# One transformer layer on one core: the second half (output projection, norms, FFN) reordered, x1 turned by DMA instead of by TensorE

## The chip, the cores and the metric

One core of a Trainium2 chip runs the whole program. The metric is the device time in microseconds (us); lower is better. PE is TensorE, DVE is VectorE, ACT is ScalarE, POOL is GpSimd, SP is the engine that issues the DMAs. One execution of each kernel was also recorded by the hardware profiler; its rows are quoted below.

## What is computed

The input x has 2 x 1024 rows of 256 numbers (float32).

```python
x = _layernorm(x + attn(x))          # 16 heads of 16, rotary embedding, softmax, Wo and bias
x = _layernorm(x + ffn(x))
# ffn(x):
gate, up = split(x @ ternary_quant(w_gate_up).T)      # 256 -> 1024 and 1024
h  = silu(gate) * up
hn = h * rsqrt(mean(h*h) + eps)                       # rms_norm over 1024
return hn @ ternary_quant(w_proj).T                   # 1024 -> 256
```

## The kernel before

The kernel is written engine by engine: each engine has its own list of instructions, and semaphores tie the lists together. An engine takes its list strictly in order, so whatever stands behind a waiting instruction waits with it.

**First half.** 16 pairs of heads are worked off in 16 steps and one more half step (step 16): scores, exponentials, probabilities times values. Its last step already starts the second half: the weights are turned, the first tiles are projected (lines 652 to 674). The last product of probabilities and values (`values(PAIRS, ...)`, line 677) lies in PSUM bank 6, and ACT copies it out (`copy_out`, line 733), SP then moves it to its place and its row sums to `rsum` (lines 396 and 397).

**Second half.** 16 tiles t = 0 to 15 of 128 rows. `tiles` (line 314) calls `one(t)` on each engine's list for t = 0 to 18, and in one call different stages of several tiles are worked on. For one tile the stages are:

- `normalize(t)` (DVE, L898): attention output times the reciprocal of its row sum. Tiles 0 to 7 need the first three blocks of reciprocals, tiles 8 to 15 also the fourth, which is inverted late (`invert_sums(B * KT - 1)`, L887), stored (L403) and loaded back spread out, 512 KB (L408).
- `project_out` (PE, L581, float32) into PSUM bank 5; DVE adds the residual into the buffer `y` (L960) and takes statistics (L962, L965); POOL makes the inverse deviation (L1100, L1102).
- x1: DVE normalizes into `resid` (L918), splits it into a high and a low float16 part (L926, L933). PE turns the four 128x128 pieces (`turn_x1`, L574) into bank 7, ACT copies them to SBUF (L766; DVE for the first two tiles, L904).
- `gate_up` (PE, L593): four chunks of 512 columns, 16 matmuls, into banks 0 to 3. Chunks 0 and 1 (gate) may be overwritten when silu of the tile before is done, chunks 2 and 3 (up) when its product is done.
- silu (ACT, L754), product (DVE, L940, counted in `hid_done`), squares and their sum (ACT, L771), inverse root (POOL, L1105, L1108).
- high half (ACT, L759) and low half (DVE, L951) of the scaled hidden rows; SP turns each by a DMA transpose (`turn_h`, L454), 128x1024 float16 at a time. The last two tiles (`BY_DMA = NT - 2`) are turned by PE (L610) and copied by ACT (L749) and DVE (L946).
- `down` (PE, L625), 16 matmuls into the other half of bank 7; DVE adds x1 (L914), statistics (L922, L930), POOL the inverse deviation (L1095, L1097), DVE the result (L956), SP stores it (L462).

In `one(t)` PE does `gate_up(t)`, `turn_x1(t + 1)`, `project_out(t + 2)`, the down projection of t - 2. DVE interleaves the second norm of t - 3 with the first norm of t + 1, so that an instruction rarely stands right behind the one whose result it takes; then come product(t), low half(t - 1), result(t - 3), residual(t + 2), `normalize(t + 3)`. SP does `turn_h(t)` for both halves and the store two tiles behind. The order is written by hand; only semaphores hold instructions back.

Of the kernel before, what the change touches and what calls it, by code (L numbers as in the profile page):

```python
# [70 lines left out]
BY_DMA = NT - 2  # L71
# [5 lines left out]
def layer(nc, x, x_t, w_qk, b_qk, w_v, b_v, w_o, b_o, w_gu, w_p, tables, eye, scratch, rden_scratch, out):  # L77
    with ExitStack() as ctx:
# [83 lines left out]
        y = [later(D, F32) for _ in range(2)]  # L162
# [73 lines left out]
        hT_sb = [sem("hT_high_sb"), sem("hT_low_sb")]  # L236
        hT_landed = [[sem(f"hT_{name}_landed{u}") for u in range(2)] for name in ("high", "low")]
# [76 lines left out]
        def tiles(eng, one):  # L314

            for t in range(NT + 3):
                one(t, t % 2, (t - 3) // 2)

        def late(t):

            return isinstance(t, int) and t >= NT - 1
# [8 lines left out]
        def _(sp):  # L332
# [67 lines left out]
            def spread_reciprocals(first, last):  # L400

                sp.wait_ge(rinv_ready, last)
                sp.dma_start(rden_scratch[first:last].rearrange("b p n -> p b n"), rinv[:, first:last]  # L403
                             ).then_inc(rinv_stored, 16)
                sp.wait_ge(rinv_stored, 32 if last == B * KT else 16)
                for n in range(first, last):
                    src = rden_scratch[n].rearrange("(h a) n -> h (a n)", h=BH).rearrange("h (o t) -> h o t", o=1)
                    sp.dma_start(rden.rearrange("p k (b t) -> p (k b) t", b=B)[:, n], src.to_broadcast([BH, HD, S])  # L408
                                 ).then_inc(rden_loaded, 16)

# [15 lines left out]
            def step(i, k, at):  # L426
# [17 lines left out]
                if isinstance(i, int) and i == LOOP_STEPS + 1:  # L444
                    spread_reciprocals(0, B * KT - 1)

            steps(sp, step)
            spread_reciprocals(B * KT - 1, B * KT)

            def turn_h(t, a):  # L450

                sp.wait_ge((hh_done, hl_done)[a], t + 1)
                ge(sp, down, t - 1)
                sp.dma_start_transpose(hT[t % 2][:, a], hhl[t % 2][:, a]).then_inc(hT_landed[a][t % 2], 16)  # L454

            for t in range(-2, NT):
                if t + 2 < BY_DMA:
                    for a in range(2):
                        turn_h(t + 2, a)
                if t >= 0:  # L460
                    sp.wait_ge(zo_done, t + 1)
                    sp.dma_start(out[t * P:(t + 1) * P, :], zo[t % 2]).then_inc(out_stored[t % 2], 16)  # L462
# [5 lines left out]
        def _(pe):  # L468
# [108 lines left out]
            def project_out(t, u):  # L577
                pe.wait_ge(aT_done, t + 1)
                ge(pe, y_done, t)
                for kt in range(KT):  # L580
                    mm = pe.matmul(op, aT[u][:, kt, :], wo[:, kt, :], start=(kt == 0), stop=(kt == KT - 1))  # L581
                mm.then_inc(o_proj, 1)

            def gate_up(t, u, c):

                if c == 0:
                    pe.wait_ge(x1T_sb, t + 1)
# [12 lines left out]
            def one(t, u, r):  # L600
                begun = isinstance(t, int) and t == 0
# [3 lines left out]
                if exists(t - 2, NT) and t - 2 >= BY_DMA:  # L605
                    for a in range(2):
                        ge(pe, hT_sb[a], t - 2 - BY_DMA)
                        pe.wait_ge((hh_done, hl_done)[a], t - 1)
                        for f in range(FT):
                            tr = pe.transpose(hTp[a][:, f * P:(f + 1) * P], hhl[u][:, a, f * P:(f + 1) * P], eyeh[:])  # L610
                        tr.then_inc(hT_ready, 1)
                if exists(t + 1, NT) and not begun:
                    turn_x1(t + 1, 1 - u)
                if exists(t + 2, NT) and not begun:
                    project_out(t + 2, u)
                if exists(t - 2, NT):
                    pe.wait_ge(x1T_sb, t + 2 if exists(t + 1, NT) else NT)
                    ge(pe, z_done, t - 2)
                    for a in range(2):
                        if t - 2 < BY_DMA:  # L620
                            pe.wait_ge(hT_landed[a][u], 16 * ((t - 2) // 2 + 1))
                        else:
                            pe.wait_ge(hT_sb[a], t - 1 - BY_DMA)
                        for f in range(FT):
                            mm = pe.matmul(dp, hT[u][:, a, f, :], wpT[:, f, :],  # L625
                                           start=(a == 0 and f == 0), stop=(a == 1 and f == FT - 1))
                    mm.then_inc(down, 1)

            def step(i, k, at):
                for s in range(ST if exists(i) else HALF):  # L630
# [28 lines left out]
                    if isinstance(i, int) and i == PAIRS - 1:  # L659
# [4 lines left out]
                        if s in (4, 5):  # L664
                            project_out(s - 4, s - 4)
                        if s == 6:
                            turn_x1(0, 0)
                    if not exists(i):
# [4 lines left out]
                        if s == 2:  # L673
                            project_out(2, 0)
# [4 lines left out]
            pe.wait_ge(o_ready, 2 * PAIRS)  # L679
            tiles(pe, one)  # L680
# [3 lines left out]
        def _(act):  # L684
# [57 lines left out]
            def one(t, u, r):  # L742
                nu = 1 - u

                def copy_hT(a):
                    if exists(t - 2, NT) and t - 2 >= BY_DMA:
                        act.wait_ge(hT_ready, 2 * (t - 2 - BY_DMA) + (a + 1))
                        ge(act, down, t - 3)
                        act.activation(hT[u][:, a].rearrange("p f t -> p (f t)"), hTp[a], ACT.Copy).then_inc(hT_sb[a], 1)  # L749

                if exists(t, NT):
                    act.wait_ge(gate, t + 1)
                    ge(act, hid_done, t)
                    act.activation(silu, gu[:, 0:F], ACT.Silu).then_inc(silu_done, 1)  # L754
# [5 lines left out]
                copy_hT(0)  # L760
                if not late(t):
                    copy_hT(1)
                if exists(t + 1, NT) and t != 0:
                    act.wait_ge(x1T_ready, t + 2)
                    ge(act, up, t)
                    act.activation(x1T[nu].rearrange("p a k t -> p (a k t)"), x1Tp, ACT.Copy).then_inc(x1T_sb, 1)  # L766
# [25 lines left out]
            steps(act, step)  # L792
            copy_out(PAIRS - 1, 1)
            tiles(act, one)


        @block.vector
        def _(dve):
# [90 lines left out]
            def normalize(t, u):  # L889

                if isinstance(t, int):
                    pairs = PAIRS - BUFS if t < 6 else PAIRS
# [13 lines left out]
            def one(t, u, r):  # L906
                T, nu = t + 2, 1 - u
                begun = isinstance(t, int) and t == 0
                if isinstance(t, int) and t == -2:
                    normalize(0, 0)  # L910

                if exists(t - 3, NT):
                    dve.wait_ge(down, t - 2)
                    dve.tensor_tensor(z[nu], dp, row(resid, t - 3), ALU.add).then_inc(z_done, 1)  # L914
                if exists(t + 1, NT):
                    x1 = row(resid, t + 1)
                    dve.wait_ge(rs1_done, t + 2)
# [263 lines left out]
```

## Time and profile before

| | |
|---|---|
| median of 3 runs | 567.76 us (567.37 to 568.33) |
| profiled execution, its own time | 567.78 us |
| span of that execution, first to last instruction | 566.0 us |
| mean granted clock of PE | 0.988 |
| PE busy | 535.5 us (95%) |
| DVE busy | 472.3 us (83%) |
| ACT busy | 398.5 us (70%) |
| POOL busy | 210.1 us (37%) |
| chain that ended last | PE 78%, DVE 12%, issue 4%, ACT 2%, POOL 2%, DMA 1% |

A share of busy time is a mean over stages: the first half fills most of the span, and what concerns this change is the stretch from about 444 us on. In a timeline row the first number is the start from the span's beginning, the second the length; "[0.42 <-POOL rs L1102]" says that the engine had been idle for 0.42 us and what ended it. PE rows are modelled at their ends, so the distance from start to start is the better reading there.

### The profile page before, as it was taken

Reading aid. Unit: us, or ns where it says so; the run is one execution under the profiler, and the core shown is the slowest. Engines: PE = TensorE matmul, PEld = TensorE weight load, DVE = VectorE, ACT = ScalarE, POOL = GpSimd, SP = SyncE. Lnnn points to the kernel's source line nnn. Section 1 sums busy time; section 2 is a strip of 40 time slices with the busy share of each in tenths; the row PEclk is TensorE's granted clock in tenths of the full one; section 3 lists DMA queues with packets and bytes.
Section 4 is the critical chain, followed back from the end, with each engine's and each line's share of the span. In section 5 each row is a group of like instructions: output and inputs, shape, how many; then the busy total and the mean of one; then the engine's idle time right before and its main releaser. Section 6 shows DMA issues by size and latency. Waiting matters only on the chain.

```text
span 566.0 us, 8983 instructions
## 1 busy us (share of the span) xinstructions
PE 535.5 (95%) x2932; PEld 207.1 (37%) x2932; DVE 472.3 (83%) x858; ACT 398.5 (70%) x713; POOL 210.1 (37%) x406
## 2 busy tenths in 40 slices
PE   8975999999999999999999999999999979999985
PEld 3343522332233332333333333333242345566653
DVE  4997999898988989989889898898854288888873
ACT  6444646878888788787887887878778555555551
POOL 0666601253333542434325333321351033443331
PEclk9997999999999999999999999999999999999997
DMA  8969604302203123022130330302200084555630
GB/s 284 358 155 247 154 17 152 65 7 62 62 11 62 27 42 67 7 62 51 23 62 7 61 65 10 62 7 69 66 7 7 10 115 93 94 94 100 107 84 28
DMA packets 55214, 43.31 MB, mean 77 GB/s; under 512 B 35072, under 2 KB 48768, under 8 KB 55168
## 3 DMA queue, kind: packets, MB, share of 16 engines
q1 hardware_dynamic: 55168, 42.75, 32.8%
q8 instruction: 23, 0.38, 0.3%
q14 instruction: 23, 0.19, 0.1%
HBM read 24.45 MB, written 8.52 MB: 58 GB/s over the span
## 4 chain that ended last, share of the span: by engine, by line
PE 78%; DVE 12%; issue 4%; ACT 2%; POOL 2%; DMA 1%; DVEq 0%; POOLq 0%; ACTq 0%
PE psum L534 23%; PE psum L520 22%; PE psum L505 20%; PE psum L593 5%; PE psum L625 3%; PE psum L491 2%; DVE mx L845 2%; DVE resid L825 2%; DVE probs L825 1%; DVE probs L951 1%; PE psum L581 1%; DMA probs<-probs 1%; POOL rs L1102 1%; PE psum L481 1%; PE psum L472 1%
## 5 line engine op out<-in xcount | busy, mean ns | idle before, releaser
L845 DVE TENSOR_REDUCE mx<-psum 128x1 f32<-128x512 f32 x512 | 320.3, 683 | 36.0 <-PE psum L505 34.0
L778 ACT ACTIVATE probs<-psum 128x512 f32<-128x512 f32 x512 | 273.8, 597 | 74.8 <-PE psum L520 73.4
L505 PE MATMUL psum<-stage 96*128 96x512 bf16 x512 | 192.2, 382 | 7.3 <-DVE mx L845 3.8
L520 PE MATMUL psum<-stage 99*128 99x512 bf16 x512 | 192.4, 382 | 1.6 <-ACT probs L778 1.6
L534 PE MATMUL psum<-probs,vst 128*32 128x512 f32 x1024 | 140.5, 605 | 0.0
L520 PEld LDWEIGHTS psum<-stage 99*128 99x128 bf16 x512 | 49.4, 97 | 149.6 <-ACT probs L778 94.3
L505 PEld LDWEIGHTS psum<-stage 96*128 96x128 bf16 x512 | 49.6, 98 | 70.8 <-DVE mx L845 38.8
L593 PE MATMUL psum<-wT,stage 128*128 128x512 bf16 x256 | 58.2, 379 | 1.2 <-ACT osb L733 0.8
L1068 POOL TENSOR_TENSOR tq<-tsign 128x512 bf16<-128x512 bf16 x12 | 13.9, 1157 | 73.3 <-ACT tsign L788 73.3
L754 ACT ACTIVATE stage<-psum 128x1024 f32<-128x1024 f32 x16 | 16.4, 1022 | 33.0 <-PE psum L593 33.0
L534 PEld LDWEIGHTS psum<-probs,vst 128*32 128x32 f32 x1024 | 20.7, 108 | 45.4 <-ACT probs L778 33.8
L1031 POOL CAST negm<-nm 128x8 bf16<-128x8 f32 x32 | 6.1, 190 | 83.9 <-DVE nm L861 83.9
L625 PE MATMUL psum<-wT,probs 128*128 128x256 bf16 x256 | 32.5, 282 | 4.8 <-ACT probs L749 2.9
L593 PEld LDWEIGHTS psum<-wT,stage 128*128 128x128 f16 x256 | 24.7, 98 | 30.9 <-issue 4.3
L1100 POOL TENSOR_SCALAR ve<-mv 128x1 f32<-128x1 f32 x16 | 6.6, 414 | 78.8 <-DVE mv L965 78.8
L481 PE MATMUL psum<-early,wqk 128*128 128x512 f32 x64 | 28.7, 602 | 3.3 <-DVE probs L825 2.6
L940 DVE TENSOR_TENSOR stage<-stage,psum 128x1024 f32<-128x1024 f32 x16 | 19.5, 1220 | 14.3 <-ACT stage L754 7.5
L625 PEld LDWEIGHTS psum<-wT,probs 128*128 128x128 f16 x256 | 24.6, 101 | 12.4 <-issue 4.7
L759 ACT ACTIVATE probs<-stage,inv 128x1024 f16<-128x1024 f32 x16 | 18.4, 1148 | 6.2 <-POOL inv L1108 6.2
L1049 POOL TENSOR_SCALAR gscale<-gsum 128x8 bf16<-128x8 f32 x12 | 2.8, 236 | 51.8 <-DVE gsum L854 51.8
L771 ACT ACTIVATE stage<-stage 128x1024 bf16<-128x1024 f32 x16 | 16.9, 1056 | 5.5 <-DVE stage L940 5.4
L951 DVE SCALAR_TENSOR_TENSOR probs<-stage,inv,probs 128x1024 f16<-128x1024 f32 x16 | 20.5, 1279 | 0.2 <-ACT probs L759 0.2
(89 smaller groups left out, 519.9 us busy)
## 6 DMA issues: line engine op xcount, KB each, us to landing
stage<-qk_parts SPq DMA_DIRECT2D x32, 192.0 KB, 3.7
stage<-qk_parts SPq DMA_DIRECT2D x32, 128.0 KB, 4.0
qk_parts<-part SPq DMA_DIRECT2D x8, 384.0 KB, 4.9
qk_parts<-wT SPq DMA_DIRECT2D x8, 384.0 KB, 4.8
early<-x_t SPq DMA_DIRECT2D x4, 512.0 KB, 7.8
attn<-w_gu SPq DMA_DIRECT2D x1, 2048.0 KB, 13.0
stage<-qk_parts SPq DMA_DIRECT2D x32, 64.0 KB, 4.0
resid<-x SPq DMA_DIRECT2D x2, 1024.0 KB, 7.0
```

What stands on the lines that cost most here:

```text
L481: mm = pe.matmul(projected[2 * a + e], wqk[:, a, kt, e * P:(e + 1) * P], xT[:, c, kt, :], start=(kt == 0), stop=(kt == KT - 1))
L505: pe.matmul(scores[turn_of(m)], qst[0:KROWS, kk, h, t * P:(t + 1) * P], kst[0:KROWS, kk, h, half * CH:(half + 1) * CH], start=True, stop=T ...
L520: pe.matmul(scoresT[bank_of(i, m)], kst[0:KROWS + MROWS, kk, h, key * P:(key + 1) * P], qst[0:KROWS + MROWS, kk, h, c * CH:(c + 1) * CH], ...
L534: mm = pe.matmul(pv[32 * g:32 * g + 32, :], vst[:, (k + d) % 2, key, h, :], probs[:, (4 * s + g) % 8, :], start=(key == 0), stop=(key == S ...
L593: mm = pe.matmul(gu[:, c * CH:(c + 1) * CH], x1T[u][:, a, kt, :], wguT[:, kt, c * CH:(c + 1) * CH], start=(a == 0 and kt == 0), stop=(a == ...
L625: mm = pe.matmul(dp, hT[u][:, a, f, :], wpT[:, f, :], start=(a == 0 and f == 0), stop=(a == 1 and f == FT - 1))
L759: act.activation(hhl[nu][:, 0], hid[nu], ACT.Copy, scale=inv[:, nu:nu + 1]).then_inc(hh_done, 1)
L778: act.activation(probs[:, m % 8, :], scoresT[bank_of(i, m)], ACT.Exp, scale=SCALE).then_inc(exp_done, 1)
L825: dve.scalar_tensor_tensor(out=rot[m][:, e], in0=by_two(projected[2 * a + e]), scalar=bqk[:, 2 * a + e:2 * a + e + 1], in1=tab[:, :, cols] ...
L845: dve.tensor_reduce(mx[:, h, c // 2, c % 2:c % 2 + 1], scores[turn_of(m)], AX_X, ALU.max).then_inc(sc_used, 1)
L940: dve.tensor_tensor(hid[u], silu, gu[:, F:2 * F], ALU.mult).then_inc(hid_done, 1)
L951: dve.scalar_tensor_tensor(out=hhl[nu][:, 1], in0=hid[nu], scalar=inv[:, nu:nu + 1], in1=hhl[nu][:, 0], op0=ALU.mult, op1=ALU.subtract).th ...
```

## The change

- x1 of tiles 2 to 15 is turned by a DMA transpose that SP issues (128x512 float16, one per tile), in the call `one(t)` for tile t + 2. PE's four transposes and ACT's copy go for these tiles; tiles 0 and 1 stay as they were, and DVE copies them.
- The residual is added in place into `resid`; `y` is gone.
- `project_out` writes to bank 5 (tiles 0 to 2 and the even ones) or bank 4 (odd from 3), the down projection to bank 7 or bank 6 by the tile's parity. PE's wait for the copy out of bank 6 moves from ahead of the second half of `gate_up(0)` to ahead of the down projection of tile 1.
- `project_out` runs one tile further ahead: tile t + 3 in `one(t)`; tile 2 and its residual, the first norm of tile 1 and `normalize` up to tile 3 move into the last steps of the first half. On DVE `one(t)` is now: second residual and statistics (t - 3), [t = 1: `invert_sums`], first norm and split (t + 2), `normalize(t + 4)`, result (t - 3), product(t), low half (t - 1), residual and statistics (t + 3).
- ACT takes silu of tile 0 ahead of the last copy of probabilities times values.
- SP: the fourth block of reciprocals is stored in `one(1)` and loaded in `one(3)`, where it was stored and loaded ahead of the first `turn_h`.
- Only the last tile is turned by PE (`BY_DMA = NT - 1`). PE holds back the down projections of tiles 12 and 13 until after `gate_up(15)`; then come 14 (high), the turning of 15, 14 (low), 15.

```diff
-BY_DMA = NT - 2
+BY_DMA = NT - 1
...
-        hTp = [bank(4).bitcast(F16), bank(6).bitcast(F16)]
-        op = bank(5)[:, 0:D]
-        x1Tp, dp = bank(7).bitcast(F16)[:, 0:2 * D], bank(7)[:, D:2 * D]
+        hTp = [bank(4).bitcast(F16), bank(5).bitcast(F16)]
+        op = [bank(4 if t > 2 and t % 2 else 5)[:, 0:D] for t in range(NT)]
+        x1Tp = bank(7).bitcast(F16)[:, 0:2 * D]
+        dp = [bank(7)[:, 0:D], bank(6)[:, 0:D]]
...
+            def turn_x1(t):
+                sp.wait_ge(x1l_done, t + 1)
+                sp.wait_ge(up, t - 1)
+                sp.dma_start_transpose(x1T[t % 2].rearrange("p a k t -> p (a k) t"), x1hl[t % 2].rearrange("p a n -> p (a n)")
+                                       ).then_inc(x1T_landed[t % 2], 16)
...
+                if i == PAIRS:
+                    turn_x1(2)
                 if last:
                     move_out(*last, 1)
...
+            def one(t, u):
+                if 3 <= t + 2 < NT:
+                    turn_x1(t + 2)
+                if t == 1:
+                    store_reciprocals(B * KT - 1, B * KT)
+                if 0 <= t - 1 < BY_DMA:
+                    for a in range(2):
+                        turn_h(t - 1, a)
+                if t == 3:
+                    load_reciprocals(B * KT - 1, B * KT)
+                if exists(t - 3, NT):
+                    sp.wait_ge(zo_done, t - 2)
+                    sp.dma_start(out[(t - 3) * P:(t - 2) * P, :], zo[1 - u]).then_inc(out_stored[1 - u], 16)
...
+            def one(t, u):
                 if exists(t, NT):
-                    for c in range(F // CH if begun else 0, 2 * F // CH):
+                    for c in range(F // CH if t == 0 else 0, 2 * F // CH):
                         gate_up(t, u, c)
+                if exists(t + 3, NT):
+                    project_out(t + 3)
+                if exists(t - 2, NT - 4):
+                        project_down(t - 2, a)
+                if t == NT - 1:
+                    for n in (NT - 4, NT - 3):
+                        for a in range(2):
+                            project_down(n, a)
+                    project_down(NT - 2, 0)
+                    turn_last(0)
+                    turn_last(1)
+                    project_down(NT - 2, 1)
                     for a in range(2):
+                        project_down(NT - 1, a)
...
-            pe.wait_ge(o_ready, 2 * PAIRS)
...
             steps(act, step)
+            take_silu(0)
             copy_out(PAIRS - 1, 1)
...
+            def one(t, u):
+                if t < NT - 1:
+                    if exists(t - 3, NT):
+                        second_residual(t - 3)
+                    if t == 1:
+                        invert_sums(B * KT - 1)
+                    if exists(t + 2, NT):
+                        layer_norm(t + 2)
+                    if exists(t + 4, NT):
+                        normalize(t + 4, u)
+                    if exists(t - 3, NT):
+                        finish(t - 3)
+                    product(t)
+                    if exists(t - 1, NT):
+                        low_half(t - 1)
+                    if exists(t + 3, NT):
+                        residual(t + 3)
+                if t == NT - 1:
+                    product(t)
+                    low_half(t - 1)
+                    second_residual(t - 3)
+                if t == NT:
+                    second_residual(t - 3)
+                    low_half(t - 1)
+                    finish(t - 4)
+                    finish(t - 3)
+                    dve.wait_ge(hT_ready, 2)
+                    dve.wait_ge(down, NT - 2)
+                    dve.tensor_copy(hT[1 - u][:, 1].rearrange("p f t -> p (f t)"), hTp[1]).then_inc(hT_sb[1], 1)
+                if t > NT:
+                    second_residual(t - 3)
+                    finish(t - 3)
...
+            def one(t, u):                                  # POOL
+                if exists(t - 3, NT) and t != NT - 1:
+                    second_deviation(t - 3)
                 if exists(t, NT):
+                    inverse_norm(t)
+                if exists(t + 3, NT):
+                    deviation(t + 3)
+                if t == NT - 1:
+                    second_deviation(t - 3)
```

`residual` holds L960, L962 and L965 one right behind the other, each waiting for the one before; `second_residual` the same for L914, L922 and L930; `layer_norm` L918, L926 and L933; `finish` is L956, `product` L940, `low_half` L951.

## Rows read from the trace of the kernel before

**Rows 1.** Chain of waits, 446 to 470 us: start, length, what.

```profile
455.61 7.20 DMA probs<-probs
```

**Rows 2.** Timeline of PE, one tile.

```profile
477.95 3.62 PE L593 MATMUL psum<-wT,stage 128*128 128x512 bf16 x16
481.40 0.39 PE L574 MATMUL psum<-eyeh,stage 128*128 128x128 f16 x4
481.63 1.08 PE L581 MATMUL psum<-wo,stage 128*128 128x256 f32 x4
482.55 1.91 PE L625 MATMUL psum<-wT,probs 128*128 128x256 bf16 x16
484.29 3.62 PE L593 MATMUL psum<-wT,stage 128*128 128x512 bf16 x16
```

**Rows 3.** Timeline of DVE, part of one tile.

```profile
488.36 1.22 DVE L940 TENSOR_TENSOR stage<-stage,psum 128x1024 f32<-128x1024 f32 x1
489.50 1.28 DVE L951 SCALAR_TENSOR_TENSOR probs<-stage,inv,probs 128x1024 f16<-128x1024 f32 x1
490.69 0.41 DVE L956 TENSOR_SCALAR stage<-stage,mv,rs 128x256 f32<-128x256 f32 x1
491.02 0.42 DVE L960 TENSOR_TENSOR stage<-psum,resid 128x256 f32<-128x256 f32 x1
491.47 0.43 DVE L962 BATCH_NORM_STATS2 st<-stage 128x6 f32<-128x256 f32 x1
492.00 0.18 DVE L965 BATCH_NORM_AGGREGATE mv<-st 128x2 f32<-128x6 f32 x1
492.20 0.43 DVE L898 TENSOR_TENSOR stage<-attn,early 128x256 f32<-128x256 f32 x1
...
493.38 0.41 DVE L918 TENSOR_SCALAR resid<-stage,mv,rs 128x256 f32<-128x256 f32 x1 [0.42 <-POOL rs L1102]
```

**Rows 4.** Timeline of DVE, the products of tiles 3 and 15.

```profile
468.47 1.22 DVE L940 TENSOR_TENSOR stage<-stage,psum 128x1024 f32<-128x1024 f32 x1 [1.79 <-PE psum L593]
...
547.83 1.22 DVE L940 TENSOR_TENSOR stage<-stage,psum 128x1024 f32<-128x1024 f32 x1 [2.35 <-PE psum L593]
```

**Rows 5.** Timeline of all engines, start of the second half.

```profile
447.06 0.59 ACT L733 ACTIVATE osb<-psum 64x512 f32<-64x512 f32 x1 [1.15 <-PE psum L534]
...
447.80 1.89 PE L593 MATMUL psum<-wT,stage 128*128 128x512 bf16 x8 [0.78 <-ACT osb L733]
...
450.02 1.22 DVE L940 TENSOR_TENSOR stage<-stage,psum 128x1024 f32<-128x1024 f32 x1 [7.53 <-ACT stage L754]
...
453.53 0.41 DVE L918 TENSOR_SCALAR resid<-stage,mv,rs 128x256 f32<-128x256 f32 x1 [0.30 <-POOL rs L1102]
...
454.65 1.21 DVE L940 TENSOR_TENSOR stage<-stage,psum 128x1024 f32<-128x1024 f32 x1
```

**Rows 6.** Timeline of SP, the first three loads of reciprocals.

```profile
388.90 1.89 SPq L408 DMA_DIRECT2D early<-row_sums  x3
```

**Rows 7.** Windows: length, busy time and count of PE, PEld, DVE, ACT, POOL, clock, DMA, GB/s.

```profile
390.00:391.00 1.00, 1.00 (x8) 0.36 (x5) 0.64 (x2) 0.29 (x1) 0.00 (x0) 1.00 0.28 106
...
402.00:403.00 1.00, 1.00 (x6) 0.47 (x5) 0.64 (x2) 0.82 (x2) 0.00 (x0) 1.00 0.43 102
```

**Rows 8.** The line of the DMA transposes: issue in ns, and landing.

```profile
L454 SPq DMA_TRANSPOSE probs<-probs x28: 1231/1244/3510, 455.6 to 543.7; - x28
...
DMA to landing us min/median/max: 3.0/3.1/7.2
```

**Rows 9.** Timeline of all engines, the end.

```profile
551.28 1.15 ACT L759 ACTIVATE probs<-stage,inv 128x1024 f16<-128x1024 f32 x1 [1.05 <-POOL inv L1108]
...
553.48 3.57 PE L625 MATMUL psum<-wT,probs 128*128 128x256 bf16 x16 [2.56 <-ACT probs L749]
...
561.22 0.42 DVE L914 TENSOR_TENSOR stage<-psum,resid 128x256 f32<-128x256 f32 x1 [1.41 <-PE psum L625]
```

**Rows 10.** Windows, the end.

```profile
553.40:557.00 3.60, 3.52 (x18) 2.49 (x19) 0.67 (x2) 0.00 (x0) 0.00 (x0) 0.50 0.11 36
```

More of the change, by code:

```diff
@@ L312, in exists, with tiles @@
             return not isinstance(i, int) or 0 <= i < limit
-        def tiles(eng, one):
+        def tiles(one):
             for t in range(NT + 3):
-                one(t, t % 2, (t - 3) // 2)
-        def late(t):
-            return isinstance(t, int) and t >= NT - 1
+                one(t, t % 2)
         def tile(t):
@@ L444, in step @@
                 if isinstance(i, int) and i == LOOP_STEPS + 1:
-                    spread_reciprocals(0, B * KT - 1)
-            steps(sp, step)
[L448 to L462, printed above, removed]
+                    store_reciprocals(0, B * KT - 1)
+                    load_reciprocals(0, B * KT - 1)
+            def one(t, u):
[11 more added lines that the diff above has]
+                    sp.dma_start(out[(t - 3) * P:(t - 2) * P, :], zo[1 - u]).then_inc(out_stored[1 - u], 16)
+            steps(sp, step)
+            tiles(one)
             for u in range(2):
@@ L678, in _ @@
             pe.wait_ge(exp_done, TILES * PAIRS)
-            pe.wait_ge(o_ready, 2 * PAIRS)
-            tiles(pe, one)
+            tiles(one)
         @block.scalar
@@ L739, in _, with take_silu @@
                 cast_weights(n - 2)
-            def one(t, u, r):
-                nu = 1 - u
[L745 to L754, printed above, removed]
+            def take_silu(t):
+                act.wait_ge(gate, t + 1)
+                ge(act, hid_done, t)
+                act.activation(silu, gu[:, 0:F], ACT.Silu).then_inc(silu_done, 1)
+            def one(t, u):
+                nu = 1 - u
+                if exists(t, NT) and t > 0:
+                    take_silu(t)
                 if exists(t - 1, NT):
@@ L759, in one @@
                     act.activation(hhl[nu][:, 0], hid[nu], ACT.Copy, scale=inv[:, nu:nu + 1]).then_inc(hh_done, 1)
[L760 to L766, printed above, removed]
+                if t == NT:
+                    act.wait_ge(hT_ready, 1)
+                    act.wait_ge(down, NT - 2)
+                    act.activation(hT[nu][:, 0].rearrange("p f t -> p (f t)"), hTp[0], ACT.Copy).then_inc(hT_sb[0], 1)
                 if exists(t, NT):
@@ L991, in step @@
                     dve.wait_ge(res_done, 1)
-                    for t in (-2, -1):
-                        one(t, t % 2, 0)
+                    normalize(0, 0)
+                    normalize(1, 1)
+                    residual(0)
+                    normalize(2, 0)
+                    layer_norm(0)
+                    residual(1)
+                    normalize(3, 1)
+                    copy_x1T(0, 0)
+                    layer_norm(1)
+                    copy_x1T(1, 1)
+                    residual(2)
             steps(dve, step)
-            tiles(dve, one)
+            tiles(one)
         @block.gpsimd
@@ L1127, in step @@
                 if isinstance(i, int) and i == PAIRS - 1:
-                    for t in (-2, -1):
-                        one(t, t % 2, 0)
+                    for t in range(3):
+                        deviation(t)
             steps(pool, step)
-            tiles(pool, one)
+            tiles(one)
 def rope_tables():
```

222 lines of the change are left out of this document (109 added, 113 removed).

## The prediction, made before the changed kernel was run

> **What bounds the kernel now.** I read the chain of waits first. From 447 us on it is no longer the attention's matmuls alone: it runs over PE, DVE and POOL in turn, and once over a DMA of 7.20 us, the first transpose of the hidden rows, for which PE waits at the start [rows 1]. Then I read PE's timeline. From start to start a tile costs 3.45 (gate and up), 0.23 (x1 turned), 0.92 (output projection) and 1.74 (down projection), together 6.34 us [rows 2]. From product(3) to product(15) the twelve tiles took 79.36 us, 6.61 each [rows 4], so PE waits for 0.27 us of a tile. DVE's timeline shows why: it is nearly as full. Start to start its instructions cost 1.14 (product), 1.19 (low half), 0.33 (result), then 0.45, 0.53 and 0.20 (residual, statistics, aggregate, each taking the result of the one before); and it stands 0.42 us in every tile until POOL has made the deviation, 1.38 after the aggregate began [rows 3]. So PE and DVE both bound the stretch, and taking work from PE alone is worth little.
>
> I write P(t) for the start of product(t). All sums are made in the profiled execution: span 566.0, its own time 567.78, so 1.78 lies outside; the median of the runs is 567.76, the same.
>
> **Steady tiles.** PE loses the 0.23 of the turning: 6.11. ACT loses a copy, and it is not the bound. DVE keeps all its instructions, but in another order. The new list is: second residual 1.18 (0.45 + 0.53 + 0.20), first norm 1.12 (start to start over the three, 453.53 to 454.65 [rows 5]), normalize 0.34 (no row of its own; I take it like result), result 0.33, product 1.14, low half 1.19, residual 1.18: 6.48 us. POOL's 1.38 for the first norm now lies behind the second residual (0.20 + 1.18 = 1.38), just hidden; for the result it lies behind first norm and normalize (0.20 + 1.12 + 0.34 = 1.66), hidden. So the wait of 0.42 goes, but three-instruction chains now wait on themselves, and DVE becomes the bound at 6.48 against PE's 6.11. A steady tile gains 0.13, not 0.23 or 0.5.
>
> What is it worth that an instruction waits on the one right before it? Residual to statistics, with such a wait, is 0.45 apart; result to residual, without, 0.33, at equal lengths of 0.41 to 0.43 [rows 3]. I take the rows. The Trainium skill ("VectorE: DVE Perf Modes", section "The DRAIN you can't avoid") says otherwise: eight copies took the same time with a semaphore after each as with one after the last, so the wait costs nothing extra. By that rule DVE's new sum would be about 0.5 lower and PE the bound; the trace speaks against it here.
>
> **Do transposes land in time?** A transpose of a 128x1024 half costs SP 1.24 and lands 3.1 after its issue [rows 8]. x1T is half as large: I take 3.1 for it as well (bounds 3.0 and 7.2, the row's ends), and for SP 0.62 to 1.24. It is issued at about P(t) - 0.6, when the split of t + 2 is done, and PE wants it for gate_up(t + 2) at about P(t) + 6.4: hidden, with 3.9 to spare. The low half of t - 1 is done at P(t) + 1.14 + 1.28 = 2.42, lands at 5.55; then down's second half 0.87, gate and up 3.45 and 0.28 (gate and up of tile 15 end 0.28 before its product) give product(t + 2) at P(t) + 10.15, while two DVE periods are 12.96. So 2.8 are spare there. SP's list per tile is at most 3 x 1.24 and a store: no bound.
>
> **Start.** PE no longer waits 0.78 for the copy out of bank 6, so the up half of tile 0 starts at 447.02 instead of 447.80 [rows 5] and lasts 1.73. ACT has been idle for 1.15 before that copy of 0.59; with silu ahead of both it ends 1.74 earlier than 450.02, at 448.3. DVE was idle for 7.53 before product(0) [rows 5], which covers residual(2), the deviation, the first norm of 2 and normalize(4), 0.98 + 1.38 + 1.12 + 0.34 = 3.8. P(0) = 447.02 + 1.73 + 0.28 = 449.0.
> Then POOL is late twice. The deviation of tile 3 stands in POOL's list behind the inverse root of tile 0, which comes 3.45 after the product [rows 9], plus 1.1: first norm of 3 at 453.55. The inversion of the last sums is placed ahead of it and waits for SP's moves, which now stand behind the first x1T; I expect them at about 453, so they add nothing, or 1 us if they are late. P(1) = 453.55 + 1.12 + 0.34 = 455.0. For tile 4 nothing stands between aggregate and first norm: 455.0 + 1.14 + 1.19 + 0.98 + 1.38 + 1.12 + 0.34 = 461.2 = P(2). P(3) = P(2) + 6.48 = 467.65, against 468.47 [rows 4]. The 7.20 of rows 1 is gone, since the 512 KB load no longer goes ahead of the first transpose, but only 0.8 of it arrives at product(3).
>
> **The load, moved.** normalize(8) on DVE is the first that needs the fourth block of reciprocals. It comes at P(3) + 1.14 + 1.19 + 1.18 + 1.18 + 1.12 = 473.45. SP issues the load only after the low half of tile 2: done at P(3) + 2.42 = 470.07, then 1.24 of issue, so at 471.3. How long does it take? Three such loads, issued from 388.90 [rows 6], moved bytes from about 390.2 to 403.0 [rows 7]: 4.25 each after 1.3 of start. So it lands at about 477.1 with 0.2 for the semaphore, and DVE stands 3.65 us. Bounds: 0, if one load alone goes faster than three in a row, and 5.0, if it takes the 7.2 of a DMA that stood behind such a load. Behind the waiting normalize(8) stand result(1), product(4), low half(3), residual(7); for product(4) PE's up(5) waits. DVE being the bound, nothing makes it up. P(4) = 467.65 + 6.48 + 3.65 = 477.8.
>
> **To the last product.** Seven tiles of 6.48: P(11) = 523.15. Two without normalize, 6.14: P(13) = 535.45. Then residual and first norm are gone, but the result now stands right behind its aggregate: 1.14 + 1.19 + 0.98 + 1.38 + 0.33 = 5.0, P(14) = 540.45. PE holds the downs of 12 and 13 back, so up(15) follows product(14) directly: 1.22 + 1.73 + 0.28, P(15) = 543.7, against 547.83 [rows 4].
>
> **Tail, from P(15).** Before: 566.0 - 547.83 = 18.17. In it PE idles 2.56 and then needs 3.57 for sixteen down matmuls [rows 9] that cost 1.74 elsewhere [rows 2], at a granted clock of 0.50, the lower level [rows 10]. Now: up(15) ends at -0.28, downs 12 and 13 last until 3.2. The transposes of 14 wait for down(12), 1.46, so issue at 1.75 and 3.0, landed at 4.85 and 6.1. down(14) high 4.85 to 5.72; the high half of 15 is there at 3.45 + 1.15 = 4.6 [rows 9], its turning ends at 6.2; the low half comes at 3.48 + 1.18 + 1.28 = 5.95, turned at 6.65; down(14) low until 7.5, beside it the two copies; down(15) until 9.35. But DVE takes second residual(14) at 7.8 and result(14) must wait: 7.8 + 0.98 + 1.38 = 10.15, and only 0.33 later, at 10.5, comes residual(15). From there to the end it was 566.0 - 561.22 = 4.78 [rows 9]. Tail: 15.3. End: 559.0, 7.0 earlier; time 567.78 - 7.0 = 560.8.
>
> **Rivals.**
> 1. No stall at normalize(8): the load lands by 473.5. For it: a load alone may be faster; against: the steady rate in rows 7. 560.8 - 3.65 = 557.1.
> 2. Waits of DVE on itself are free, so PE bounds at 6.11: eight tiles from P(3) to P(11) gain 0.37, 3.0 together: 557.8. This is the skill's rule above at work; against it rows 3.
> 3. PE's clock falls in the tail. PE has 1.65 idle before down(14), against 2.56 in rows 9. The remaining 4.4 of PE work would double; 0.9 of that is hidden behind result(14): 564.3. For it: the idle time is not much shorter. Against: the waits near 455 to 463 left it alone.
> 4. Slower: the third transpose per tile crowds the one DMA queue, and the low half lands late. Spare are 2.8, so from a landing of 5.9 on each us costs 0.5 per tile, over twelve tiles 6 us. At 7.1 the gain is gone; at 8 it is 573. For it: the one transpose that did stand behind other traffic took 7.2 [rows 8]. Against: that was a 512 KB load, four times an x1T, and the median of 28 is 3.1.
> That the turning is not really taken off the path (PE waiting for x1T instead) would need a landing above 7.0 and is part of the fourth.
>
> **Chances.** Forecast 0.49, first rival 0.13, second 0.13, third 0.13, fourth 0.12. About 0.2% either way is what a measurement can tell here; of the fourth, 0.03 ends within that and 0.09 above, and 0.01 each is left for sums of small misses. Faster 0.86, same 0.04, slower 0.10. Likeliest 560.8 (own range 558.5 to 563); range 556.0 to 565.5, which leaves out the first two rivals together and most of the fourth.
>
> **What would show it.** In the new trace: DVE with hardly a gap at 6.4 to 6.5 a tile between products 5 and 11; one DVE wait of 3 to 4 us for a DMA ahead of normalize(8); residual(2) in the gap before product(0); PE idle before down(14) for the transposes, and the last residual held by result(14). Wrong: PE waiting on transposes in every tile, DVE periods of 6.1 or above 6.7, no wait at normalize(8), or a clock of 0.5 in the tail.

## The result, and where the time went

| | before | changed |
|---|---|---|
| median of the runs, us | 567.57 (565.75 to 568.33, 4 runs) | 559.79 (559.58 to 560.77, 4 runs) |
| span of the profiled execution, us | 566.0 | 557.8 |

The ratio is 0.987, 95% interval 0.985 to 0.990: faster by 7.8 us. The forecast was 560.8.

The page of the changed kernel has this for the whole span (busy time, share of the span, instructions):

```profile
PE 527.0 (94%) x2850; PEld 203.0 (36%) x2860; DVE 473.1 (85%) x857; ACT 390.4 (70%) x698; POOL 206.2 (37%) x406
```

Such shares of a whole span don't show what the change did; the products do. P(t) is again the start of product(t) on DVE, and the table cuts the span at four of them, in the profiled executions:

| stretch | before | changed | difference | forecast of the difference |
|---|---|---|---|---|
| start to P(3) | 468.47 | 467.17 | -1.30 | -0.82 |
| P(3) to P(4) | 6.34 | 11.55 | +5.21 | +3.81 |
| P(4) to P(13), nine tiles | 60.03 | 55.73 | -4.30 | -2.38 |
| P(13) to P(15) | 12.99 | 8.16 | -4.83 | -4.74 |
| P(15) to the end | 18.17 | 15.19 | -2.98 | -2.87 |
| sum | | | -8.20 | -7.00 |

So the change gains 13.4 us in four places and pays 5.2 of it back in one. That place is seen in DVE's timeline (start, length, line, operation, out<-in; in brackets the idle time before it and what ended it):

```profile
472.42 0.43 DVE L959 SCALAR_TENSOR_TENSOR stage<-resid,stage 128x256 f16<-128x256 f32 x1
478.06 0.43 DVE L928 TENSOR_TENSOR stage<-attn,early 128x256 f32<-128x256 f32 x1 [5.21 <-DMA early<-row_sums]
478.40 0.41 DVE L979 TENSOR_SCALAR stage<-stage,mv,rs 128x256 f32<-128x256 f32 x1
478.72 1.22 DVE L987 TENSOR_TENSOR stage<-stage,psum 128x1024 f32<-128x1024 f32 x1
```

L928 is normalize(8), which stands 5.21 us until the fourth block of reciprocals is there; product(4) (L987) stands two instructions behind it. SP's timeline has the issue of that load, and what it issued after it on the same queue:

```profile
471.05 0.67 SPq L408 DMA_DIRECT2D early<-row_sums  x1
471.78 0.45 SPq L476 DMA_DIRECT2D out<-stage  x1
473.13 1.23 SPq L421 DMA_TRANSPOSE stage<-stage  x1
474.46 1.29 SPq L415 DMA_TRANSPOSE probs<-probs  x1
```

From issue to use the load took 478.06 - 471.05 = 7.01 us. In the chain of waits of before there was a DMA of 7.20 us as well, on another transfer [rows 1]; in the changed kernel's chain it is this load (start, length, what):

```profile
471.05 6.81 DMA early<-row_sums
```

**The steady tile.** One tile on DVE, which answers to [rows 3]:

```profile
491.22 1.22 DVE L987 TENSOR_TENSOR stage<-stage,psum 128x1024 f32<-128x1024 f32 x1
492.35 1.28 DVE L995 SCALAR_TENSOR_TENSOR probs<-stage,inv,probs 128x1024 f16<-128x1024 f32 x1
493.54 0.42 DVE L940 TENSOR_TENSOR resid<-psum,resid 128x256 f32<-128x256 f32 x1
494.00 0.43 DVE L942 BATCH_NORM_STATS2 st<-resid 128x6 f32<-128x256 f32 x1
494.53 0.18 DVE L945 BATCH_NORM_AGGREGATE mv<-st 128x2 f32<-128x6 f32 x1
494.63 0.42 DVE L967 TENSOR_TENSOR stage<-psum,resid 128x256 f32<-128x256 f32 x1
...
497.46 1.22 DVE L987 TENSOR_TENSOR stage<-stage,psum 128x1024 f32<-128x1024 f32 x1
```

No bracket stands in it: the wait of 0.42 for the deviation [rows 3] is gone, and a tile costs 497.46 - 491.22 = 6.24 (6.25 on the mean of the seven from P(4) to P(11) = 522.46), against 6.69 on the same seven before. Read the starts: residual to statistics is 0.46 and statistics to aggregate 0.53, but aggregate to the next only 0.10.

**The end.** PE's timeline from the last gate and up on, which answers to [rows 9]:

```profile
542.35 3.66 PE L621 MATMUL psum<-wT,probs 128*128 128x256 bf16 x32
547.75 1.03 PE L621 MATMUL psum<-wT,probs 128*128 128x256 bf16 x8 [1.74 <-DMA probs<-probs]
...
549.51 2.83 PE L621 MATMUL psum<-wT,probs 128*128 128x256 bf16 x24
```

The 32 matmuls of the two downs that were held back come first; then PE waits 1.74 for the transpose of tile 14. Twenty-four matmuls take 2.83, where sixteen had taken 3.57 [rows 9]. The windows of the end and of the stretch behind the load (length, busy time and count of PE, PEld, DVE, ACT, POOL, granted clock, DMA share, GB/s) show the reason:

```profile
545.00:550.00 5.00, 3.26 (x39) 2.80 (x37) 4.18 (x11) 1.90 (x3) 3.28 (x6) 1.00 0.64 131
550.00:554.00 4.00, 2.34 (x22) 1.74 (x19) 2.61 (x7) 0.29 (x1) 0.78 (x2) 1.00 0.12 38
...
480.00:483.00 3.00, 3.00 (x8) 1.11 (x9) 2.83 (x6) 2.97 (x4) 1.35 (x4) 0.52 0.26 49
```

While PE still works in the tail its clock is 1.00, the upper level, against 0.50 [rows 10]. It is in the stretch behind the load that the clock is now down, to 0.52.

### The profile page after: what moved, and what is told of

Its sections match the earlier page's. It is cut to its first block, busy times and chain, and to the rows that moved or that the text cites. A ratio compares the mean times of both kernels' runs of the same rounds, so it can differ in the third digit from the quotient of the medians.

```text
span 557.8 us, 8829 instructions
## 1 busy us (share of the span) xinstructions
PE 527.0 (94%) x2850; PEld 203.0 (36%) x2860; DVE 473.1 (85%) x857; ACT 390.4 (70%) x698; POOL 206.2 (37%) x406
## 4 chain that ended last, share of the span: by engine, by line
PE 76%; DVE 14%; DMA 5%; issue 3%; SPq 1%; ACT 1%; POOL 0%; DVEq 0%; POOLq 0%; ACTq 0%
PE psum L551 23%; PE psum L537 22%; PE psum L522 19%; PE psum L638 4%; PE psum L508 2%; PE psum L621 2%; DMA probs<-probs 2%; DVE mx L875 2%; DVE resid L855 2%; DVE probs L855 2%; DVE stage L987 1%; DMA stage<-nmT 1%; DVE probs L995 1%; DMA early<-row_sums 1%; PE psum L599 1%
## 5 line engine op out<-in xcount | busy, mean ns | idle before, releaser
L621 PE MATMUL psum<-wT,probs 128*128 128x256 bf16 x256 | 31.0, 273 | 5.2 <-DMA probs<-probs 5.1
L1180 POOL TENSOR_SCALAR veh<-ssq 128x1 f32<-128x1 f32 x16 | 3.0, 191 | 57.5 <-ACT stage L800 57.5
L987 DVE TENSOR_TENSOR stage<-stage,psum 128x1024 f32<-128x1024 f32 x16 | 19.5, 1216 | 1.7 <-ACT stage L781 0.9
L498 PEld LDWEIGHTS psum<-early,wqk 128*128 128x128 f32 x64 | 11.8, 190 | 20.4 <-issue 19.1
```

The source lines that it names most:

```text
L498: mm = pe.matmul(projected[2 * a + e], wqk[:, a, kt, e * P:(e + 1) * P], xT[:, c, kt, :], start=(kt == 0), stop=(kt == KT - 1))
L621: mm = pe.matmul(dp[t % 2], hT[t % 2][:, a, f, :], wpT[:, f, :], start=(a == 0 and f == 0), stop=(a == 1 and f == FT - 1))
L987: dve.tensor_tensor(hid[t % 2], silu, gu[:, F:2 * F], ALU.mult).then_inc(hid_done, 1)
```

## The experiments

Theory: DVE's list bounds the steady tiles, the load placed into SP's `one(3)` costs what the trace shows, and the new order of the tail gives the rest; turning x1 by DMA gives little by itself. The rivals were that the turning is the gain, that the stall at normalize(8) would only come back elsewhere, and that the order of the tail is worth nothing, or far more.

**The load one tile earlier.**

```diff
-                if t == 3:
+                if t == 2:
                     load_reciprocals(B * KT - 1, B * KT)
```

> Only edit against the changed kernel: the load of the fourth block of reciprocals stands in SP's one(2) instead of one(3). Theory: in the changed kernel DVE stood 5.21 us ahead of normalize(8) for this load and made none of it up, since DVE is the bound. One tile earlier it is issued at about 464.7, lands by 471.9, and DVE comes at 472.9: the wait goes, 559.8 - 5.0 = 554.8 us (554.3 to 555.8). Rival: the wait was cover for transposes that are late anyway, or the load now delays the transposes of tiles 1 and 2 so that PE and DVE stand there; then half or more comes back: 557 or above.

Measured: 555.46 us (554.50 to 556.53), ratio 0.978 (0.975 to 0.981). In its DVE timeline the same place has no wait, as was expected:

```profile
472.00 0.43 DVE L959 SCALAR_TENSOR_TENSOR stage<-resid,stage 128x256 f16<-128x256 f32 x1
472.34 0.42 DVE L928 TENSOR_TENSOR stage<-attn,early 128x256 f32<-128x256 f32 x1
...
473.00 1.21 DVE L987 TENSOR_TENSOR stage<-stage,psum 128x1024 f32<-128x1024 f32 x1
```

P(3) to P(4) is 6.25 instead of 11.55. The load is issued at 464.16, 8.2 before it is used. Of the 5.3 gained there 0.8 goes again between P(13) and P(15), 8.97 instead of 8.16; PE's timeline shows it waiting 1.50 there for a transpose, where the changed kernel waited 0.38 and 0.59:

```profile
528.78 1.91 PE L621 MATMUL psum<-wT,probs 128*128 128x256 bf16 x16 [1.50 <-DMA probs<-probs]
```

The stall was a real cost, of 4.3 by the medians (559.79 - 555.46), 4.9 by the spans and 5.2 by the ratios, and lay in where the load was put.

**The load earlier still**, right behind its store and ahead of the first transposes:

```diff
                 if t == 1:
                     store_reciprocals(B * KT - 1, B * KT)
+                    load_reciprocals(B * KT - 1, B * KT)
...
-                if t == 3:
-                    load_reciprocals(B * KT - 1, B * KT)
```

> Only edit against the changed kernel: the load of the fourth block stands right behind its store in SP's one(1), ahead of the first transposes of the hidden rows, as it did in the kernel before. Theory: the wait at normalize(8) goes, but the first transposes land 4 us late as they did before, down(0) comes late and second residual(0) holds DVE for about 2.5: 557 us (556 to 558.5), between the place in one(2) and the changed kernel. Rival: where the load stands does not matter as long as normalize(8) need not wait: 555.5.

Measured: 562.72 us (561.93 to 563.22), ratio 0.991 (0.988 to 0.993): 2.9 above the changed kernel by the medians (the intervals of the two ratios just overlap), where 557 was expected, so a miss. There is no wait at normalize(8), but SP's timeline has the load ahead of the first hidden rows, and their pair of transposes takes 5.77 to issue, against 3.80 in the changed kernel. In the chain of waits the DMA for which PE waits takes 7.40:

```profile
458.19 0.67 SPq L408 DMA_DIRECT2D early<-row_sums  x1
458.91 5.77 SPq L415 DMA_TRANSPOSE probs<-probs  x2
```

```profile
458.91 7.40 DMA probs<-probs
```

PE waits for them, and DVE for PE. After its 6.87 of idle time PE's granted clock is 0.50 (466 to 470 us), and its sixteen matmuls take 3.59 instead of 1.91, which the expectation did not have:

```profile
466.35 3.59 PE L620 MATMUL psum<-wT,probs 128*128 128x256 bf16 x16 [6.87 <-DMA probs<-probs]
```

```profile
469.98 0.42 DVE L966 TENSOR_TENSOR stage<-psum,resid 128x256 f32<-128x256 f32 x1 [5.10 <-PE psum L620]
```

P(3) comes at 474.12, 6.95 later than in the changed kernel, instead of a stall of 5.21 a tile later. This is the 7.20 of [rows 1] back again. The load has a place where nothing is seen to wait for it, between the two: behind the transposes of tiles 0 and 1 and some 8 us ahead of its use.

**x1 of all tiles turned by PE**, the projection in bank 5 alone, ACT's copy behind its squares:

```diff
             def one(t, u):                      # SP
-                if 3 <= t + 2 < NT:
-                    turn_x1(t + 2)
...
                 if exists(t + 3, NT):           # PE
                     project_out(t + 3)
+                if exists(t + 2, NT):
+                    turn_x1(t + 2, u)
```

> The changed kernel with x1 of all tiles turned by PE and copied by ACT (four transposes behind project_out, the copy behind the squares, into bank 4; project_out in bank 5 alone); order and all else as changed. Theory: the turning itself is worth little, because DVE at 6.25 us a tile was the bound and PE with the turning needs 6.34: about 0.1 a tile over ten tiles, 561 us (560.3 to 563). Rival: the DMA transposes are what made it faster, 0.23 of PE and the waits around it in 14 tiles: 564 or above.

Measured: 561.02 us (560.32 to 561.35), ratio 0.988 (0.985 to 0.990). PE's timeline has the four transposes back in every tile (L588), and a tile of 492.71 - 486.42 = 6.29:

```profile
486.42 3.62 PE L632 MATMUL psum<-wT,stage 128*128 128x512 bf16 x16
...
490.74 0.39 PE L588 MATMUL psum<-eyeh,stage 128*128 128x128 f16 x4
...
492.71 3.62 PE L632 MATMUL psum<-wT,stage 128*128 128x512 bf16 x16
```

DVE still does a tile in 6.25 (P(4) 478.68, P(11) 522.41). The intervals of this kernel and the changed one overlap: the turning by DMA, which names the change, is worth about 1 us or nothing. With it PE has a reserve, as it needs 6.11 a tile (read in the last run below) against DVE's 6.25; without it the two are level.

**The downs of tiles 12 and 13 back in their places**, the same kernel on two chips:

```diff
-                if exists(t - 2, NT - 4):
+                if exists(t - 2, NT - 2):
                     for a in range(2):
                         project_down(t - 2, a)
                 if t == NT - 1:
-                    for n in (NT - 4, NT - 3):
-                        for a in range(2):
-                            project_down(n, a)
                     project_down(NT - 2, 0)
```

> The changed kernel with the down projections of tiles 12 and 13 where the loop would put them (in one(14) and one(15)), not held back behind gate_up(15). Theory: holding back only lets product(15) come 1.7 earlier and fills PE while the halves of 14 are turned; without it the last product is 1.7 later and the tail from there hardly shorter: 561 us (560.5 to 562). Rival: this order is what took most of the 7.8 us that the stretch from product(13) to the end got shorter: 564 or above. Second rival: the wait of the transposes of 14 for down(12) goes, and nothing is lost: 559.8.

> The kernel of the third experiment once more (downs of 12 and 13 not held back), since its profiled execution was 5.6 us longer than the other four. Theory: time as there, 561 to 562 us; product(15) 1.5 to 2 us later than in the changed kernel and a tail about as long, 15.2.

Measured: 561.73 us (561.13 to 567.36), ratio 0.989 (0.986 to 0.992), and 562.89 (561.47 to 564.89), ratio 0.991 (0.988 to 0.994). The profiled execution of the first was its longest one, 567.36, so the trace is read from the second. There a down stands between the last two gate-and-ups again:

```profile
537.42 3.62 PE L638 MATMUL psum<-wT,stage 128*128 128x512 bf16 x16
540.88 1.91 PE L621 MATMUL psum<-wT,probs 128*128 128x256 bf16 x16
542.84 3.40 PE L638 MATMUL psum<-wT,stage 128*128 128x512 bf16 x15
```

P(13) to P(15) is 10.73 instead of 8.16, and P(15) to the end 14.8 instead of 15.19: 2.1 us between P(13) and the end. By the ratios it is 0.9 and 2.2 us, with intervals that overlap the changed kernel's, so the whole time alone does not show it. By the trace holding the downs back is worth about 2, neither nothing nor all of the 7.8 that the changed kernel gained from P(13) on.

**The kernel before with one tile turned by PE at the end instead of two:**

```diff
-BY_DMA = NT - 2
+BY_DMA = NT - 1
```

> The kernel before with one constant changed: BY_DMA = NT - 1, so that tile 14 too is turned by DMA, in the old order. Theory: the 7.8 us that product(13) to the end got shorter come from the order (downs held back as work for PE while 14 and 15 are turned, so no clock of 0.50), not from the way of turning; alone it changes little, 568 us (566.5 to 569), with PE idle and its clock down in the tail as before. Rival: turning 14 by DMA is what shortens the tail: 565 or below.

Measured: 567.03 us (564.90 to 567.57), ratio 0.9975 (0.9956 to 0.9994), that is 1.4 faster than before (0.3 to 2.5). Near what the theory gave, but not in the way it said: the clock was expected down as before. PE, however, now idles 1.82 and 1.07 ahead of the two halves of down(14), not 2.56 at once [rows 9]; the eight matmuls of each half take 1.03 and 1.05, where all sixteen had taken 3.57, and the window has a clock of 1.00, where it was 0.50 [rows 10]:

```profile
553.25 1.03 PE L625 MATMUL psum<-wT,probs 128*128 128x256 bf16 x8 [1.82 <-DMA probs<-probs]
```

```profile
553.00:557.00 4.00, 2.68 (x30) 2.27 (x31) 2.65 (x6) 1.27 (x2) 0.99 (x3) 1.00 0.47 105
```

In that execution P(15) to the end is 564.8 - 549.79 = 15.0, 3.2 less than in the kernel before. P(3), however, is 1.95 later, 470.42. Of this 1.49 lies between P(2) and P(3), where PE waits 2.40 in all for the first transposes behind the load and waited 1.04 before; the edit does not touch them. So the spans of the two executions differ by only 1.2, near the 1.4 over the runs. The kernel before was recorded once, so whether its clock falls in the tail every time is not known. In the traces this one constant is enough to shorten the tail as much as the whole change does; what the new order adds lies ahead of P(15).

**DVE's dependent instructions set apart, in two ways.** If a wait on the instruction right before it costs an instruction time, alternating two independent chains gains it. First, the second residual alternating with the first norm, and the result between residual and statistics, with the low half moved behind them:

```diff
+                    mixed(second_parts(t - 3) if exists(t - 3, NT) else [], norm_parts(t + 2) if exists(t + 2, NT) else [])
                     if exists(t + 4, NT):
                         normalize(t + 4, u)
-                    if exists(t - 3, NT):
-                        finish(t - 3)
                     product(t)
+                    mixed(residual_parts(t + 3) if exists(t + 3, NT) else [], [lambda: finish(t - 3)] if exists(t - 3, NT) else [])
                     if exists(t - 1, NT):
                         low_half(t - 1)
-                    if exists(t + 3, NT):
-                        residual(t + 3)
```

`mixed` takes one instruction from each list in turn.

> The changed kernel with DVE's order in the steady tiles interleaved: second residual, its statistics and aggregate alternate with the three of the first norm, the result of t-3 goes between residual and statistics of t+3, low half behind them. Same instructions, same number of semaphores. Theory (a wait on the instruction right before costs about 0.12): DVE's sum falls from 6.25 to about 5.6, PE bounds at 6.11, tiles 4 to 11 take 6.11 to 6.2 each, 558.8 us (558.3 to 559.5), and DVE shows idle time waiting for PE. Rival (the waits are free, and DVE pays per instruction): 6.25 a tile stays, 559.8.

Measured: 571.78 us (568.96 to 572.15), ratio 1.006 (1.003 to 1.009): slower than before, and the largest miss. A tile takes 7.01 (P(6) 494.60, P(9) 515.64). The spacing that was the point is there; DVE's timeline:

```profile
488.71 0.42 DVE L942 TENSOR_TENSOR resid<-psum,resid 128x256 f32<-128x256 f32 x1
489.05 0.41 DVE L1015 TENSOR_SCALAR stage<-stage,mv,rs 128x256 f32<-128x256 f32 x1
489.37 0.42 DVE L946 BATCH_NORM_STATS2 st<-resid 128x6 f32<-128x256 f32 x1
...
490.00 1.28 DVE L1031 SCALAR_TENSOR_TENSOR probs<-stage,inv,probs 128x1024 f16<-128x1024 f32 x1
...
492.94 0.41 DVE L965 TENSOR_SCALAR resid<-resid,mv,rs 128x256 f32<-128x256 f32 x1 [1.32 <-POOL rs L1203]
```

Residual to result 0.34 and result to statistics 0.32, where residual to statistics alone is 0.46. But the last row has a new wait, 1.32 for POOL, which comes in nearly every tile; without it a tile would be 7.01 - 1.32 = 5.69, near the 5.6 that the theory gave for DVE's list. POOL's timeline beside it:

```profile
490.07 1.27 POOL L1217 TENSOR_SCALAR veh<-ssq 128x1 f32<-128x1 f32 x1 [1.98 <-ACT stage L800]
...
492.35 0.56 POOL L1203 TENSOR_TENSOR rs<-ve,neghalf 128x1 f32<-128x1 f32 x1
```

and the same instruction in the changed kernel:

```profile
487.45 0.19 POOL L1180 TENSOR_SCALAR veh<-ssq 128x1 f32<-128x1 f32 x1 [3.10 <-ACT stage L800]
```

One number per partition, 0.19 there and 1.27 here, where it begins 0.07 after DVE's low half (490.00, 1.28) and ends with it. The deviation for which DVE waits stands behind it in POOL's list.

So the second way leaves the low half where it was: normalize goes between the second residual and its statistics, and the result behind the low half, between the first residual and its statistics. With it come the load in `one(2)` and, at the end, residual(15) ahead of result(14).

```diff
+                    ahead = [lambda: normalize(t + 4, u)] if exists(t + 4, NT) else []
+                    if exists(t - 3, NT):
+                        mixed(second_parts(t - 3), ahead)
                     if exists(t + 2, NT):
                         layer_norm(t + 2)
...
                     product(t)
```

> The changed kernel with the load in one(2), and DVE's order eased without putting low half over POOL's small instructions: normalize between second residual and its statistics, the result of t-3 between residual and its statistics; in the tail residual(15) ahead of result(14). Theory: two waits on the instruction right before go, 6.25 - 0.24 = 6.01, so PE bounds at 6.11 (6.11 to 6.2), 1.0 us over the steady tiles, and 0.7 in the tail: 555.5 - 1.7 = 553.8 us (553 to 554.8). Rival: waits cost nothing, only the tail gains: 554.8. Second rival: POOL's instructions are again stretched by DVE's, and the deviation is late: above 556.

Measured: 554.09 us (552.78 to 555.45), ratio 0.975 (0.973 to 0.978), the lowest median of all and near the 553.8 expected. Its DVE timeline, with the small POOL instruction back at 0.19:

```profile
482.65 0.42 DVE L942 TENSOR_TENSOR resid<-psum,resid 128x256 f32<-128x256 f32 x1
482.99 0.41 DVE L1015 TENSOR_SCALAR stage<-stage,mv,rs 128x256 f32<-128x256 f32 x1
483.30 0.42 DVE L946 BATCH_NORM_STATS2 st<-resid 128x6 f32<-128x256 f32 x1
...
483.93 0.42 DVE L993 TENSOR_TENSOR stage<-psum,resid 128x256 f32<-128x256 f32 x1
484.27 0.42 DVE L928 TENSOR_TENSOR stage<-attn,early 128x256 f32<-128x256 f32 x1
484.60 0.42 DVE L997 BATCH_NORM_STATS2 st<-stage 128x6 f32<-128x256 f32 x1
```

```profile
482.81 0.19 POOL L1223 TENSOR_SCALAR veh<-ssq 128x1 f32<-128x1 f32 x1 [2.44 <-ACT stage L800]
```

A tile is 5.99 on DVE (P(5) 480.32, P(11) 516.26), with the same instructions as at 6.25: 0.13 for each of the two dependent pairs that were set apart. That is less than PE needs: its gate-and-ups from 475.39 to 524.24, eight tiles, start 6.11 apart and show no wait, so PE now sets the pace, as expected, and DVE only uses up the lead that PE had. Over the earlier load alone this is 1.4 us by the medians, but the two intervals overlap, so in the whole time it is not shown; in DVE's tile it is. Seven tiles gain 1.8; but normalize(8), which stands earlier in the list now, waits 1.15 for the load there, and P(11) to P(15) takes 21.36 instead of 20.96. P(15) to the end is 14.7 instead of 15.2.

## Why the sum came out near, and which of its steps did not

**Right in the sum and in most of its steps.** The start was forecast to a few tenths: P(0) 449.0 against 448.76, P(1) 455.0 against 455.00, P(2) 461.2 against 460.93. The exact P(1) is luck: what held it was not POOL's deviation of tile 3, which was there at 453.02, but the inversion of the last sums, which stood 2.10 waiting for its DMA and let the first norm start at 453.64 (forecast for it: nothing or 1 us):

```profile
453.17 0.55 DVE L917 RECIPROCAL rinv<-rsum 128x64 f32<-128x64 f32 x1 [2.10 <-DMA rsum<-osb]
```

P(2) came 0.27 early because POOL's deviation took 1.17 from the start of the aggregate, and not the 1.38 of [rows 3]. Residual(2) filled the gap ahead of product(0), and PE never waited for a turned x1. In the tail PE's idle time was 1.74 (forecast 1.65), result(14) came at P(15) + 10.14 (10.15) and residual(15) at P(15) + 10.47 (10.5), so the tail is 15.19 against 15.3. The third rival, a clock that falls in the tail, did not come (1.00). The fourth, crowded transposes, neither: the line of the x1 transposes has 2.4 us from issue to landing as median and 5.3 as the longest of 14, where 3.1 was taken.

**Mis-sized: the steady tile, 6.25 and not 6.48.** That DVE bounds it and not PE was right; the term that was off is the aggregate. I took 0.20 from an aggregate to the next instruction, from the one row where normalize follows it [rows 3]; behind it now stand others, and it is 0.10, twice a tile. The rest is in first norm (1.09 instead of 1.12) and hundredths. This made P(4) to P(13) 1.9 shorter than forecast. The second rival, that waits of DVE on itself are free and PE bounds at 6.11, is not what happened: the waits cost 0.13 each in both kernels that set them apart, and in the second DVE's tile got 0.26 shorter with the same instructions. The Trainium skill ("VectorE: DVE Perf Modes", section "The DRAIN you can't avoid") has a semaphore after each of eight copies cost nothing extra; these dependent chains don't agree, and the rows decide.

**Mis-sized: the load, 5.21 of stall and not 3.65.** This lies beyond the upper bound that I gave, 5.0. DVE came there at 472.85 (forecast 473.45) and the load was issued at 471.05 (471.3), which makes 0.35 of the difference; the other 1.2 is the transfer, 7.0 from issue to use where I summed 5.8 from the rate of three loads issued together [rows 6, 7]. What else stood on the queue behind it, a store and two transposes within 3.5 us, looks like the cause, but two of the runs speak against most of it. With x1 turned by PE no x1 transpose stood there, and in the last run no store, and the load still took 7.12 and 6.97 in their chains of waits:

```profile
470.70 7.12 DMA early<-row_sums
```

```profile
465.13 6.97 DMA early<-row_sums
```

In the six traces in which DVE waits for this load it took 6.81 to 7.12. A transpose of hidden rows was issued within 3.5 us behind it in all six, so what the load takes with nothing behind it is not shown. The two errors, +1.4 and -1.9, nearly cancel; with -0.5 at the start and -0.2 at the end they make up the 1.2 by which the span fell further than forecast. That the forecast came so near is partly luck.

**Not foreseen, and without cost here.** Behind the stall PE had been idle for 2.60 and its clock was down; eight matmuls took 3.54 instead of 1.9:

```profile
480.00 3.54 PE L638 MATMUL psum<-wT,stage 128*128 128x512 bf16 x8 [2.60 <-DVE stage L987]
```

P(5) still followed P(4) by 6.25, as DVE was the bound.

**What named the change was not what gained.** By the experiments: DVE's new order, 0.44 a tile over the seven from P(4) to P(11) and 0.61 over the next two, the 4.3 of the nine tiles (its rows say so, and the run with x1 turned by PE keeps the 6.25; no edit undoes the order alone); the one tile less to turn at the end and the held-back downs, 3.2 and 2.1 by their traces, of the 7.8 from P(13) on; turning x1 by DMA about 1 at most; less about 5 for the load. Of the 7.8 some 2.5 remain. They lie mostly between P(13) and P(15), which takes 12.99 before and with the one constant changed, and 10.73 in the new order with the downs in place; which edit of that order gives them is open. The shares are those of single traces: over the runs the constant gave 1.4 and the downs 0.9 and 2.2.

## What to carry to other kernels

Sum up each engine's list from start to start and not by durations, and take the step from one instruction to the next from a row where the same two follow one another; where an engine is full, put an independent instruction between two that depend on each other, but look what another engine runs at that moment. A transfer that is moved out of the way of one consumer has a new deadline: work out when it is needed, and give it what a transfer of its size took from issue to landing, not a share of several issued together. Here 5.8 was summed from such a share and 7.0 came; the page of the kernel before had 7.8 as the median of four other loads of 512 KB.

## What the runs showed of the hardware

- A POOL instruction on one number per partition took 0.19 us beside other work and 1.27 when it began during DVE's low half, which reads two tensors from SBUF. The changed kernel has another one that took this long once, in the tail, where the low half runs from 547.15 for 1.28; the same line takes 0.22 at 551.85:

```profile
547.32 1.19 POOL L1172 TENSOR_SCALAR ve<-mv 128x1 f32<-128x1 f32 x1 [0.23 <-DVE mv L972]
```

  The Trainium skill ("GPSIMD Engine Reference", section "Key points") says that POOL shares its SBUF interfaces with VectorE and contends with DVE instructions that have two SBUF inputs. The rows agree, and give the size: both times POOL's instruction ended within 0.1 of DVE's. It is seen in the kernel before too, where the first POOL instruction of the deviation starts beside normalize, which also reads two tensors from SBUF: 0.43 us in the median and 0.22 at the shortest. So part of the 1.38 [rows 3] was the order of DVE's list.
- An x1 transpose, half the size of one of the hidden rows, costs SP nearly the same, 1.20 us of issue against 1.25, but lands in 2.4 instead of 3.1 (medians of 14 and of 30 in the changed kernel).
